# A two-layer decoder block: head and row normalisation moved from VectorE to ScalarE in the projection stage

## The chip, the cores and the metric

One core of a Trainium2 chip. The time is the device time of one execution in microseconds (us); the kernel before was run three times. The engines are TensorE (PE in the profile; its weight loads are PEld), VectorE (DVE), ScalarE (ACT), GpSimd (POOL) and the queues of SyncE (SP), which issue DMA transfers. Each engine takes its instructions in order; between engines there are semaphores only.

## The reference, cut to what matters

The input is `x`, 8 batches of 256 rows of 512 values: 2048 rows, 16 tiles of 128. Layer 0 is cross attention and a quantised feed-forward part. Layer 1 is a retention-like attention, a gated projection, and a mixture of 8 experts with the best 2 chosen per row, plus a shared expert. The change touches the part of layer 1 between its attention output `O` and the input of its experts:

```
mu = O.mean(axis=-1, keepdims=True)
var = O.var(axis=-1, keepdims=True)
Y = (O - mu) / jnp.sqrt(var + GN_EPS) * gn_gamma + gn_beta
W = jax.nn.relu(x @ wg_w)
return W * Y @ wo_w
...
x = x + _L1_xattn_ref(_layernorm(x, axis=-1), ...)
x = x + _L1_ffn_ref(_layernorm(x, axis=-1), ...)
```

Two normalisations stand here: of `O` over the four heads of a row (called "group" or "heads" below, result `y_norm`), and of the updated `x` over a row (called "row", result `xn`), whose result feeds the router and the experts. Both are (value - mean) times 1/sqrt(variance + epsilon).

## The kernel before

The program runs through its phases once: layer 0's attention (to about 90 us of the span), its feed-forward part (to about 400 us), layer 1's attention (to about 475 us), the projection stage (about 475 to 585 us), then the router, the shared expert and the expert tiles. Within the projection stage each engine has its own list of instructions, written out by hand, one step after another: `for s in range(-2, TILES + 2)` with `tile_steps(s)` on VectorE and GpSimd, nearly the same on ScalarE and SyncE. In step s VectorE works on four things at once: it normalises the heads of tile s + 2, forms the gated product of tile s + 1, adds the projected output of tile s - 2, and normalises the rows of tile s - 2. A step that lacks one of these tiles leaves that part out, so steps -2 to 1 have no row part and steps 14 to 17 have no head part; steps 2 to 13, twelve of them, have all.

The path of one tile: VectorE takes statistics of its heads (`group_stats`, `group_meanvar`), copies the mean aside and adds epsilon to the variance (`group_vareps`); GpSimd raises that to the power -1/2 (`group_deviation`); VectorE normalises (`group_normalise`, output `y_norm`, one buffer for all tiles); GpSimd multiplies by gamma and adds beta (`gamma_beta`, outputs `y_gamma` and `y`). One step later VectorE multiplies `y` by the gate `w_relu` (`gate_product`, output `z`), ScalarE writes the high half of z as f16 (`split_z`), VectorE the low half (`split_z_lo`), SyncE transposes both by DMA into `zT`, and TensorE projects them (`out_project`). Then VectorE adds the result to `x_res` (`add_output`), takes row statistics (`row_stats`, `row_meanvar`, `row_vareps_mean`), GpSimd takes the power (`row_deviation`), VectorE normalises into `xn` (`row_normalise`), ScalarE writes the high half of that (`row_high`), VectorE the low half (`row_low`, output `row_parts`), and SyncE transposes it and stores it. On TensorE a step is `gate_project(s + 1)`, `out_project(s - 1)` and the small matmuls `router_logits(s - 4)`; the last three tiles' logits come behind the first two chunks of the shared expert (`up_chunk`).

Two buffers matter for order: `y_norm`, `y_gamma`, `y` and `z` have one copy each, so tile t + 1 is written only when tile t has been read; the row buffers `xn` and `row_parts` have two.

Behind the stage VectorE computes the routing (from `rank`, line 1527), GpSimd scatters the rows by expert, and the line that TensorE waits for in the shared expert is VectorE's `hp` (line 1498), which is queued behind those steps.

Of the kernel before, what the change touches and what calls it, by code (L numbers as in the profile page):

```python
# [5 lines left out]
def build_decoder_pair(nc, x_in, ctx_in, ctxT_in, mask_in, ffn_in, scales_in, dscale_in, wh_in, whT_in, wg_in, wo_in,  # L6
# [5 lines left out]
    P = 128  # L12
# [12 lines left out]
    LN_EPS = 1e-5  # L25
# [16 lines left out]
    with ctx_stack as top:  # L42
# [32 lines left out]
        row_mean = sb(top, "row_mean", [P, TILES], F32)  # L75
# [82 lines left out]
        gn_meanvar = sb(ret, "gn_meanvar", [P, 2], F32)  # L158
        gn_mean = sb(ret, "gn_mean", [P, TILES], F32)
# [3 lines left out]
        with ExitStack() as over_products:  # L163
            sb(over_products, "end_of_down", [P, 88], F32)
            for h in (1, 2):
                v.insert(h, sb(over_products, f"v{h}", [P, TILES, P], F32))
# [113 lines left out]
        row_hi, row_lo = sem("row_hi"), sem("row_lo")  # L280
# [208 lines left out]
        def _(pool):  # L489
# [42 lines left out]
            def group_deviation(t):  # L532
                pool.wait_ge(g_vareps, t + 1)
                pool.tensor_tensor(gn_rstd[:, bass.ds(t, 1)], gn_vareps[:, bass.ds(t, 1)], minus_half[:, 0:1], ALU.pow).then_inc(g_rstd, 1)
# [8 lines left out]
            def row_deviation(t):  # L543
                pool.wait_ge(nd["vareps"], t + 1)
                pool.tensor_tensor(row_rstd[:, bass.ds(t, 1)], row_vareps[:, bass.ds(t, 1)], minus_half[:, 0:1], ALU.pow).then_inc(nd["rstd"], 1)
# [409 lines left out]
        def _(act):  # L955
# [125 lines left out]

            def row_high(t):
                act.wait_ge(nd["xn"], t + 1)
                if t >= 2:
                    act.wait_ge(row_stored[t % 2], 16 * (t // 2))
                    act.wait_ge(row_turned[t % 2], 16 * (t // 2))
                act.activation(row_parts[:, t % 2, 0, :], xn[:, t % 2, :], ACT.Copy).then_inc(row_hi, 1)

            def tile_steps(s):
                if inside(s + 1):  # L1090
                    relu_gate(s + 1)
                    split_z(s + 1)
                if inside(s - 2):
                    row_high(s - 2)
# [3 lines left out]
            for s in range(-1, TILES + 2):  # L1098
                tile_steps(s)
# [64 lines left out]
        def _(dve):  # L1164
# [244 lines left out]
            def group_meanvar(t):  # L1409
                hold(dve, g_stats, t + 1)  # L1410
                dve.bn_aggr(gn_meanvar[:], gn_stats[:]).then_inc(g_meanvar, 1)

            def group_vareps(t):
                dve.wait_ge(g_meanvar, t + 1)
                dve.tensor_copy(gn_mean[:, bass.ds(t, 1)], gn_meanvar[:, 0:1])
                dve.tensor_scalar(gn_vareps[:, bass.ds(t, 1)], gn_meanvar[:, 1:2], GN_EPS, None, ALU.add).then_inc(g_vareps, 1)

            def group_normalise(t):
                dve.wait_ge(g_rstd, t + 1)
                dve.wait_ge(g_ygamma, room(g_ygamma, t))  # L1420
                dve.tensor_scalar(y_norm[:].rearrange("p (h e) -> p h e", e=P), o_tile[:, t], gn_mean[:, bass.ds(t, 1)],
                                  gn_rstd[:, bass.ds(t, 1)], ALU.subtract, ALU.mult).then_inc(g_ynorm, 1)
# [19 lines left out]
            def row_meanvar(t):  # L1442
                hold(dve, nd["stats"], t + 1)
                dve.bn_aggr(meanvar[:, 0, :], stats[:, 0, :]).then_inc(nd["meanvar"], 1)

            def row_vareps_mean(t):
                dve.wait_ge(nd["meanvar"], t + 1)
                dve.tensor_copy(row_mean[:, bass.ds(t, 1)], meanvar[:, 0, 0:1])
                dve.tensor_scalar(row_vareps[:, bass.ds(t, 1)], meanvar[:, 0, 1:2], LN_EPS, None, ALU.add).then_inc(nd["vareps"], 1)

            def row_normalise(t):
                dve.wait_ge(nd["rstd"], t + 1)
                dve.tensor_scalar(xn[:, t % 2, :], x_res[:, t, :], row_mean[:, bass.ds(t, 1)], row_rstd[:, bass.ds(t, 1)],
                                  ALU.subtract, ALU.mult).then_inc(nd["xn"], 1)
# [6 lines left out]
            def tile_steps(s):  # L1461
                if inside(s - 2):
                    add_output(s - 2)
                if inside(s + 2):
                    group_stats(s + 2)
                if inside(s - 2):
                    row_stats(s - 2)
                if inside(s + 2):
                    group_meanvar(s + 2)
                if inside(s - 2):  # L1470
                    row_meanvar(s - 2)
                if inside(s + 2):
                    group_vareps(s + 2)
                if inside(s - 2):
                    row_vareps_mean(s - 2)
                if inside(s + 1):
                    gate_product(s + 1)
                if inside(s - 2):
                    row_normalise(s - 2)
                if inside(s + 1):  # L1480
                    split_z_lo(s + 1)
                if inside(s + 2):
                    group_normalise(s + 2)
                if inside(s - 2):
                    row_low(s - 2)
# [216 lines left out]
```

## Time and profile before

| | us |
|---|---|
| median of 3 runs | 931.65 |
| the runs | 931.92, 927.15, 931.65 |
| the profiled execution | 928.38 |
| its span (first to last instruction) | 926.6 |
| TensorE busy in the span | 823.8 (89%) |
| VectorE busy | 488.5 (53%) |
| ScalarE busy | 272.2 (29%) |
| GpSimd busy | 282.6 (31%) |
| mean granted TensorE clock, share of full speed | 0.962 |

The profiled execution is 1.8 us longer than its span and 3.3 us below the median. Shares of the whole span mix phases with different limits; what the change does is read from the projection stage. In a timeline, an instruction's start and duration stand first; durations of neighbours overlap a little, so the distance between starts is what a thing costs in a row. A bracket at the end says how long the engine had been idle before it and who released it.

### The profile page before, as it was taken

Reading aid. Unit: us, or ns where it says so; the run is one execution under the profiler, and the core shown is the slowest. Engines: PE = TensorE matmul, PEld = TensorE weight load, DVE = VectorE, ACT = ScalarE, POOL = GpSimd, SP = SyncE. Lnnn points to the kernel's source line nnn. Section 1 sums busy time; section 2 is a strip of 40 time slices with the busy share of each in tenths; the row PEclk is TensorE's granted clock in tenths of the full one; section 3 lists DMA queues with packets and bytes.
Section 4 is the critical chain, followed back from the end, with each engine's and each line's share of the span. In section 5 each row is a group of like instructions: output and inputs, shape, how many; then the busy total and the mean of one; then the engine's idle time right before and its main releaser. Section 6 shows DMA issues by size and latency. Waiting matters only on the chain. (4 is left out here: it accounts for less than half of the span.)

```text
span 926.6 us, 12792 instructions
## 1 busy us (share of the span) xinstructions
PE 823.8 (89%) x4175; PEld 437.5 (47%) x4175; DVE 488.5 (53%) x871; ACT 272.2 (29%) x438; POOL 282.6 (31%) x240
## 2 busy tenths in 40 slices
PE   4787777799999999999979998997976999999993
PEld 3455433244444444486634443543443555555551
DVE  4489679838777887553447887733220221112210
ACT  1222221224545545463102222311111332233321
POOL 1011043401001000000026773066112555555554
PEclk9989997899999999999999999998997999999998
DMA  9911013336987988678035787734999988899984
GB/s 305 364 39 64 34 69 106 69 140 195 270 249 234 247 235 251 207 239 296 1 108 116 175 193 177 250 150 189 260 397 254 131 134 131 130 132 131 136 118 59
DMA packets 190085, 161.78 MB, mean 175 GB/s; under 512 B 141264, under 2 KB 155344, under 8 KB 190032
## 3 DMA queue, kind: packets, MB, share of 16 engines
q1 hardware_dynamic: 172976, 129.31, 52.2%
q0 software_dynamic: 14944, 22.85, 12.3%
q10 hardware_dynamic: 2112, 8.91, 2.4%
q8 instruction: 34, 0.56, 0.2%
q14 instruction: 19, 0.16, 0.1%
HBM read 71.11 MB, written 57.35 MB: 139 GB/s over the span
## 5 line engine op out<-in xcount | busy, mean ns | idle before, releaser
L684 PE MATMUL bank<-xT,wq 128*128 128x512 f16 (+1 forms) x768 | 175.4, 383 | 2.6 <-DVE xT L1266 2.6
L601 POOL DMA_INDIRECT out<-xn,tail x78 | 121.1, 1553 | 117.7 <-ACT xn L1143 56.8
L903 PE MATMUL bank<-experts,xgT 128*128 x468 | 140.2, 313 | 2.5 <-DMA xgT<-sorted_x 2.1
L904 PE MATMUL bank<-experts,xgT 128*128 x468 | 140.2, 313 | 0.0
L684 PEld LDWEIGHTS bank<-xT,wq 128*128 128x128 f16 x768 | 75.7, 99 | 96.3 <-issue 4.5
L1625 DVE SCALAR_TENSOR_TENSOR th<-bank,tg 128x352 f32<-128x352 f32 x39 | 20.5, 524 | 152.0 <-ACT tg L1132 152.0
L921 PE MATMUL bank<-experts,thT 128*128 x351 | 84.1, 386 | 13.0 <-DMA thT<-th_parts 11.1
L502 POOL TENSOR_SCALAR vareps<-meanvar 128x2 f32<-128x2 f32 (+1 forms) x16 | 5.8, 361 | 291.5 <-DVE meanvar L1250 220.1
L697 PE MATMUL bank<-wq,fT_hi 128*128 128x512 f16 x192 | 76.2, 397 | 19.8 <-DVE fT_lo L1327 16.7
L697 PE MATMUL bank<-wq,fT_lo 128*128 128x512 f16 x192 | 76.3, 397 | 0.0
L848 PE MATMUL bank<-xT,sw_split 128*128 128x512 f16 (+1 forms) x288 | 65.5, 389 | 6.0 <-DVE hp L1498 6.0
L1322 DVE SCALAR_TENSOR_TENSOR fused<-bank,scales,silu 128x512 f32<-128x512 f32 x48 | 35.7, 744 | 52.3 <-issue 35.1
L903 PEld LDWEIGHTS bank<-experts,xgT 128*128 128x128 f16 x468 | 45.7, 98 | 30.2 <-issue 4.1
L921 PEld LDWEIGHTS bank<-experts,thT 128*128 128x128 f16 x351 | 34.7, 99 | 51.2 <-issue 16.2
L904 PEld LDWEIGHTS bank<-experts,xgT 128*128 128x128 f16 x468 | 45.7, 98 | 26.3
L1132 ACT ACTIVATE tg<-bank 128x352 f32<-128x352 f32 x39 | 18.1, 463 | 128.8 <-PE bank L904 128.8
L806 PE MATMUL bank<-wgo_hi,zT 128*128 128x512 f16 x128 | 43.4, 402 | 10.2 <-DMA zT<-z_parts 10.0
L1311 DVE SCALAR_TENSOR_TENSOR unit_split<-unit_f,unit_split 128x1088 f16<-128x1088 f32 x36 | 46.3, 1286 | 6.4 <-ACT unit_split L997 6.3
L1013 ACT ACTIVATE fT_hi<-fused 128x512 f16<-128x512 f32 x48 | 30.0, 624 | 67.1 <-DVE fused L1322 66.9
L848 PEld LDWEIGHTS bank<-xT,sw_split 128*128 128x128 f16 (+1 forms) x288 | 31.1, 109 | 38.7 <-DVE hp L1498 6.5
L1002 ACT ACTIVATE silu<-bank,scales 128x512 f32<-128x512 f32 x48 | 32.9, 685 | 53.2 <-PE bank L684 52.9
L997 ACT ACTIVATE unit_split<-unit_f 128x1088 f16<-128x1088 f32 x36 | 39.8, 1105 | 22.6 <-DMA unit_f<-in_experts 22.5
(195 smaller groups left out, 1268.5 us busy)
## 6 DMA issues: line engine op xcount, KB each, us to landing
unit_f<-in_experts SPq DMA_DIRECT2D x36, 544.0 KB, 4.9
split_w<-unit_split SPq DMA_DIRECT2D x36, 544.0 KB, 3.7
sorted_x<-pad_row SPq DMA_DIRECT2D x3, 3341.0 KB, 25.3
raw<-in_ffn SPq DMA_DIRECT2D x12, 768.0 KB, 4.3
experts<-split_w ACTq DMA_DIRECT2D x4, 2176.0 KB, 23.4
experts<-split_w SPq DMA_DIRECT2D x16, 272.0 KB, 3.2
experts<-split_w SPq DMA_DIRECT2D x2, 2176.0 KB, 19.0
x_res<-in_x SPq DMA_DIRECT2D x8, 512.0 KB, 9.8
```

Source lines behind the costliest of these rows:

```text
L601: pool.indirect_dma_start(o, bass.IndirectOffsetOnAxis(tail[:, i, 0:1], 0), ty[:, i % YR, half[h]], None, compute_op=ALU.add,).then_inc(t_ ...
L684: last = pe.matmul(bank[at][:], wq[:, c, (t * KC + k) * P:(t * KC + k + 1) * P], part[:, k, bass.ds(g * GW, GW)], start=(k == 0 and part i ...
L697: last = pe.matmul(bank[4 + i][:], part[:, c % FR, i * P:(i + 1) * P], wq[:, c, 2 * DIM:QW], start=(c == 0 and part is fT_hi), stop=(c == ...
L806: last = pe.matmul(bank[4 + t % 2][:], zT[:, t % 2, part * KC + k, :], w[:, 1, k, :], start=(k == 0 and n == 0), stop=(k == KC - 1 and n = ...
L848: last = pe.matmul(bank[at][0:rows, :], w1_part(w, k, t * HID + c * P, rows), part[:, k, m * GW:(m + 1) * GW], start=(k == 0 and i == 0), ...
L903: pe.matmul(bank[2 * half][:, 0:HID], rows, experts[:, home, at:at + HID], start=first, stop=end)
L904: last = pe.matmul(bank[2 * half + 1][:, 0:HID], rows, experts[:, home, at + HID:at + 2 * HID], start=first, stop=end)
L921: last = pe.matmul(bank[4][:], thT[:, half, part * 3 + c, :], block[:, :, w, 2 * HID + c * P:2 * HID + (c + 1) * P], start=(c == 0 and n = ...
L997: act.activation(unit_split[:, slot, 0, :], unit_f32[:, slot, :], ACT.Copy, scale=WS).then_inc(u_hi, 1)
L1002: act.activation(silu[:, slot, :], bank[slot][:], ACT.Silu, scale=gscale[:, c:c + 1]).then_inc(b_silu, 1)
L1311: dve.scalar_tensor_tensor(unit_split[:, slot, 1, :], unit_f32[:, slot, :], WS, unit_split[:, slot, 0, :], ALU.mult, ALU.subtract).then_in ...
L1322: dve.scalar_tensor_tensor(fused[:, c % 2, :], bank[2 + slot][:], uscale[:, c:c + 1], silu[:, slot, :], ALU.mult, ALU.mult).then_inc(b_fus ...
```

## The change

The two large normalisations, 128x512 values each, move from VectorE (subtract the mean, multiply by the inverse deviation) to ScalarE, as one activation with scale = inverse deviation and bias = -mean times inverse deviation. VectorE computes that bias in a new small instruction (`gn_shift`, `row_shift`, 128x1). The aggregates (mean, variance) are written to a place of their own for each tile, so the two small copies of the mean are gone, and the two additions of epsilon, 128x1, move from VectorE to GpSimd, each ahead of its power. ScalarE's and VectorE's order in a step change with that. The waits for free buffers move with their instructions. A pad in SBUF is smaller by what the new tables take. In the diff below the first two pieces are ScalarE's, the next two GpSimd's, the last two VectorE's.

```
+            def group_normalise(t):
+                act.wait_ge(g_shift, t + 1)
+                act.wait_ge(g_ygamma, room(g_ygamma, t))
+                act.activation(y_norm[:].rearrange("p (h e) -> p h e", e=P),
+                               ctxT[:, :, t * P:(t + 1) * P], ACT.Identity, bias=gn_shift[:, t:t + 1],
+                               scale=gn_rstd[:, t:t + 1]).then_inc(g_ynorm, 1)
+            def row_normalise(t):
+                act.wait_ge(row_shifted, t + 1)
+                act.wait_ge(row_lo, room(row_lo, t))
+                act.activation(xn[:, t % 2, :], x_res[:, t, :], ACT.Identity, bias=row_shift[:, t:t + 1],
+                               scale=row_rstd[:, t:t + 1]).then_inc(nd["xn"], 1)
...
                     split_z(s + 1)
                 if inside(s - 2):
+                    row_normalise(s - 2)
+                if inside(s + 2):
+                    group_normalise(s + 2)
+                if inside(s - 2):
                     row_high(s - 2)
...
             def group_deviation(t):
+                pool.wait_ge(g_meanvar, t + 1)
+                pool.tensor_scalar(gn_vareps[:, bass.ds(t, 1)], gn_meanvar[:, t, 1:2], GN_EPS, None, ALU.add).then_inc(g_vareps, 1)
                 pool.wait_ge(g_vareps, t + 1)
...
             def row_deviation(t):
+                pool.wait_ge(nd["meanvar"], t + 1)
+                pool.tensor_scalar(row_vareps[:, bass.ds(t, 1)], row_meanvars[:, t, 1:2], LN_EPS, None, ALU.add).then_inc(nd["vareps"], 1)
                 pool.wait_ge(nd["vareps"], t + 1)
...
+            def group_shift(t):
                 dve.wait_ge(g_rstd, t + 1)
-                dve.wait_ge(g_ygamma, room(g_ygamma, t))
-                dve.tensor_scalar(y_norm[:].rearrange("p (h e) -> p h e", e=P), o_tile[:, t], gn_mean[:, bass.ds(t, 1)],
-                                  gn_rstd[:, bass.ds(t, 1)], ALU.subtract, ALU.mult).then_inc(g_ynorm, 1)
+                dve.scalar_tensor_tensor(gn_shift[:, t:t + 1], gn_meanvar[:, t, 0:1], -1.0, gn_rstd[:, t:t + 1],
+                                         ALU.mult, ALU.mult).then_inc(g_shift, 1)
...
                     row_meanvar(s - 2)
-                if inside(s + 2):
-                    group_vareps(s + 2)
-                if inside(s - 2):
-                    row_vareps_mean(s - 2)
                 if inside(s + 1):
                     gate_product(s + 1)
+                if inside(s + 2):
+                    group_shift(s + 2)
                 if inside(s - 2):
-                    row_normalise(s - 2)
+                    row_shifts(s - 2)
                 if inside(s + 1):
                     split_z_lo(s + 1)
-                if inside(s + 2):
-                    group_normalise(s + 2)
                 if inside(s - 2):
                     row_low(s - 2)
```

VectorE's instructions of one full step of the stage before, from one row aggregate to the next step's output addition (z is the gated product, z_parts and row_parts the low halves, xn and y_norm the two normalised tiles):

```order
L1444 BN_AGGR meanvar<-stats 128x2
L1415 COPY gn_mean<-gn_meanvar 128x1
L1416 TENSOR_SCALAR gn_vareps<-gn_meanvar 128x1
L1448 COPY row_mean<-meanvar 128x1
L1449 TENSOR_SCALAR row_vareps<-meanvar 128x1
L1427 TENSOR_TENSOR z<-w_relu,y 128x512
L1453 TENSOR_SCALAR xn<-x_res,row_mean,row_rstd 128x512
L1431 TENSOR_TENSOR z_parts<-z,z_parts 128x512
L1421 TENSOR_SCALAR y_norm<-ctxT,gn_mean,gn_rstd 128x512
L1458 TENSOR_TENSOR row_parts<-xn,row_parts 128x512
L1435 SCALAR_TENSOR_TENSOR x_res<-bank,x_res 128x512
```

The same stretch of VectorE in the changed kernel:

```order
L1461 BN_AGGR row_meanvars<-stats 128x2
L1444 TENSOR_TENSOR z<-w_relu,y 128x512
L1438 SCALAR_TENSOR_TENSOR gn_shift<-gn_meanvar,gn_rstd 128x1
L1465 SCALAR_TENSOR_TENSOR row_shift<-row_meanvars,row_rstd 128x1
L1448 TENSOR_TENSOR z_parts<-z,z_parts 128x512
L1470 TENSOR_TENSOR row_parts<-xn,row_parts 128x512
L1452 SCALAR_TENSOR_TENSOR x_res<-bank,x_res 128x512
```

Six instructions are gone, two of them large, and two small ones are new; `z` now follows the row aggregate directly, and both shifts stand ahead of `z_parts`. On GpSimd one full step of the stage reads, before:

```order
L545 TENSOR_TENSOR row_rstd<-row_vareps,minus_half 128x1
L534 TENSOR_TENSOR gn_rstd<-gn_vareps,minus_half 128x1
L538 TENSOR_TENSOR y_gamma<-y_norm,gamma 128x512
L541 TENSOR_TENSOR y<-y_gamma,beta 128x512
L545 TENSOR_TENSOR row_rstd<-row_vareps,minus_half 128x1
```

and in the changed kernel:

```order
L549 TENSOR_SCALAR row_vareps<-row_meanvars 128x1
L551 TENSOR_TENSOR row_rstd<-row_vareps,minus_half 128x1
L536 TENSOR_SCALAR gn_vareps<-gn_meanvar 128x1
L538 TENSOR_TENSOR gn_rstd<-gn_vareps,minus_half 128x1
L542 TENSOR_TENSOR y_gamma<-y_norm,gamma 128x512
L545 TENSOR_TENSOR y<-y_gamma,beta 128x512
```

Each power has an addition ahead of it. On ScalarE a full step of the stage was:

```order
L1074 ACTIVATE w_relu<-bank 128x512
L1080 ACTIVATE z_parts<-z 128x512
L1087 ACTIVATE row_parts<-xn 128x512
L1074 ACTIVATE w_relu<-bank 128x512
L1080 ACTIVATE z_parts<-z 128x512
```

and is now:

```order
L1080 ACTIVATE w_relu<-bank 128x512
L1086 ACTIVATE z_parts<-z 128x512
L1098 ACTIVATE xn<-x_res,row_shift,row_rstd 128x512
L1091 ACTIVATE y_norm<-ctxT,gn_shift,gn_rstd 128x512
L1106 ACTIVATE row_parts<-xn 128x512
```

The two normalisations stand between the high half of z and the high half of xn. No function table load is added, and TensorE's and SyncE's orders are as before.

## Rows read from the trace of the kernel before

**Rows 1.** Windows: engine times in the stage (windows; us, busy, instruction counts, clock, DMA).
```profile
510.00:520.00 10.00, 10.00 (x69) 4.88 (x68) 9.23 (x26) 2.70 (x6) 6.91 (x6) 1.00 0.73 170
...
530.00:540.00 10.00, 9.51 (x55) 4.15 (x53) 8.79 (x26) 3.13 (x6) 7.20 (x8) 1.00 0.90 202
...
560.00:570.00 10.00, 7.07 (x38) 2.90 (x37) 8.18 (x22) 2.78 (x5) 5.63 (x6) 0.83 0.75 185
```

**Rows 2.** Timeline of VectorE, one step (start us, us, engine, line, operation, idle).
```profile
514.52 0.69 DVE L1427 TENSOR_TENSOR z<-w_relu,y 128x512 f32<-128x512 f32 x1 [0.30 <-POOL y L541]
...
515.91 0.69 DVE L1431 TENSOR_TENSOR z_parts<-z,z_parts 128x512 f16<-128x512 f32 x1 [0.24 <-ACT z_parts L1080]
516.52 0.54 DVE L1421 TENSOR_SCALAR y_norm<-ctxT,gn_mean,gn_rstd 128x512 f32<-128x512 f32 x1
516.98 0.68 DVE L1458 TENSOR_TENSOR row_parts<-xn,row_parts 128x512 f16<-128x512 f32 x1
...
519.60 0.18 DVE L1444 BATCH_NORM_AGGREGATE meanvar<-stats 128x2 f32<-128x6 f32 x1
...
520.34 0.69 DVE L1427 TENSOR_TENSOR z<-w_relu,y 128x512 f32<-128x512 f32 x1 [0.30 <-POOL y L541]
```

**Rows 3.** Timeline of GpSimd in the same step.
```profile
514.37 0.55 POOL L545 TENSOR_TENSOR row_rstd<-row_vareps,minus_half 128x1 f32<-128x1 f32 x1
514.89 0.82 POOL L534 TENSOR_TENSOR gn_rstd<-gn_vareps,minus_half 128x1 f32<-128x1 f32 x1
517.14 1.65 POOL L538 TENSOR_TENSOR y_gamma<-y_norm,gamma 128x512 f32<-128x512 f32 x1 [1.43 <-DVE y_norm L1421]
518.96 1.27 POOL L541 TENSOR_TENSOR y<-y_gamma,beta 128x512 f32<-128x512 f32 x1 [0.17 <-issue]
```

**Rows 4.** Timeline of GpSimd, a step that has no row part.
```profile
488.86 1.26 POOL L538 TENSOR_TENSOR y_gamma<-y_norm,gamma 128x512 f32<-128x512 f32 x1 [2.21 <-DVE y_norm L1421]
```

**Rows 5.** Timeline of GpSimd, adds of epsilon, alone and beside VectorE.
```profile
8.50 0.24 POOL L502 TENSOR_SCALAR vareps<-meanvar 128x2 f32<-128x2 f32 x1 [6.52 <-DVE meanvar L1173]
...
72.36 0.77 POOL L502 TENSOR_SCALAR vareps<-meanvar 128x2 f32<-128x2 f32 x1 [10.06 <-DVE meanvar L1173]
```

**Rows 6.** Timeline of GpSimd, one quantising subtraction.
```profile
153.94 3.82 POOL L518 TENSOR_TENSOR wq<-raw,expo 128x1536 f16<-128x1536 f32 x1 [6.98 <-DVE raw L1238]
```

**Rows 7.** Timeline of VectorE in that same time.
```profile
155.82 2.50 DVE L1327 TENSOR_TENSOR fT_lo<-fused,fT_hi 128x512 f16<-128x512 f32 x1 [0.69 <-ACT fT_hi L1013]
```

**Rows 8.** Source view of line 1327 (duration ns min/median/max).
```profile
L1327 DVE TENSOR_TENSOR fT_lo<-fused,fT_hi x48: 681/684/2701, 122.6 to 392.8; 128x512 f16<-128x512 f32 x48
```

**Rows 9.** Groups of ScalarE (busy us, mean ns, idle before, releaser).
```profile
L1143 ACT ACTIVATE xn<-bank,tail 128x512 f32<-128x512 f32 x39 | 26.8, 687 | 21.6 <-PE bank L921 21.6
...
L1043 ACT ACTIVATE v<-bank 128x512 f32<-128x512 f32 x16 | 9.6, 598 | 8.2 <-PE bank L728 8.2
```

**Rows 10.** Timeline of VectorE, start of the stage.
```profile
476.31 0.18 DVE L1411 BATCH_NORM_AGGREGATE gn_meanvar<-gn_stats 128x2 f32<-128x6 f32 x1
...
480.83 0.69 DVE L1427 TENSOR_TENSOR z<-w_relu,y 128x512 f32<-128x512 f32 x1 [1.70 <-POOL y L541]
...
497.08 0.69 DVE L1427 TENSOR_TENSOR z<-w_relu,y 128x512 f32<-128x512 f32 x1 [0.52 <-POOL y L541]
```

**Rows 11.** Timeline of VectorE, end of the stage.
```profile
566.83 0.69 DVE L1427 TENSOR_TENSOR z<-w_relu,y 128x512 f32<-128x512 f32 x1 [0.65 <-POOL y L541]
...
578.05 0.69 DVE L1458 TENSOR_TENSOR row_parts<-xn,row_parts 128x512 f16<-128x512 f32 x1 [0.69 <-ACT row_parts L1087]
...
582.66 0.69 DVE L1458 TENSOR_TENSOR row_parts<-xn,row_parts 128x512 f16<-128x512 f32 x1 [0.70 <-ACT row_parts L1087]
...
587.73 0.28 DVE L1527 TENSOR_SCALAR rank<-bank 128x128 f32<-128x128 f32 x1
```

**Rows 12.** Timeline of TensorE, its longest gap before an output projection here.
```profile
566.48 0.61 PE L806 MATMUL bank<-wgo_hi,zT 128*128 128x512 f16 x1 [2.80 <-DMA zT<-z_parts]
```

**Rows 13.** Waits of TensorE from 575 to 720 us (us, times, longest).
```profile
PE bank L848 <- DVE hp L1498: 6.0, 1, 6.0
```

More of the change, by code:

```diff
@@ L74, in build_decoder_pair @@
         router_lo = sb(top, "router_lo", [P, KC, EXPERTS], F16)
-        row_mean = sb(top, "row_mean", [P, TILES], F32)
+        row_meanvars = sb(top, "row_meanvars", [P, TILES, 2], F32)
+        row_shift = sb(top, "row_shift", [P, TILES], F32)
         row_vareps = sb(top, "row_vareps", [P, TILES], F32)
@@ L157, in build_decoder_pair @@
         gn_stats = sb(ret, "gn_stats", [P, 6], F32)
-        gn_meanvar = sb(ret, "gn_meanvar", [P, 2], F32)
-        gn_mean = sb(ret, "gn_mean", [P, TILES], F32)
+        gn_meanvar = sb(ret, "gn_meanvar", [P, TILES + 1, 2], F32)
+        gn_shift = sb(ret, "gn_shift", [P, TILES], F32)
         gn_vareps = sb(ret, "gn_vareps", [P, TILES], F32)
@@ L163, in build_decoder_pair @@
         with ExitStack() as over_products:
-            sb(over_products, "end_of_down", [P, 88], F32)
+            sb(over_products, "end_of_down", [P, 56], F32)
             for h in (1, 2):
@@ L279, in build_decoder_pair @@
         d_y_ps, d_acc = sem("d_y_ps", 2 * GT), sem("d_acc", GT)
-        row_hi, row_lo = sem("row_hi"), sem("row_lo")
+        row_hi, row_lo = sem("row_hi"), sem("row_lo", 2)
+        g_shift, row_shifted = sem("g_shift"), sem("row_shifted")
         row_stored, row_turned = ([sem(f"row_{n}{i}") for i in range(2)] for n in ("stored", "turned"))
@@ L1097, in _ @@
             act.activation(router_hi[:], router_f32[:], ACT.Copy, scale=WS).then_inc(d_router_hi, 1)
-            for s in range(-1, TILES + 2):
+            for s in range(-2, TILES + 2):
                 tile_steps(s)
@@ L1410, in group_meanvar @@
                 hold(dve, g_stats, t + 1)
[L1411 to L1418, printed above, removed]
+                dve.bn_aggr(gn_meanvar[:, t, :], gn_stats[:]).then_inc(g_meanvar, 1)
+            def group_shift(t):
                 dve.wait_ge(g_rstd, t + 1)
-                dve.wait_ge(g_ygamma, room(g_ygamma, t))
-                dve.tensor_scalar(y_norm[:].rearrange("p (h e) -> p h e", e=P), o_tile[:, t], gn_mean[:, bass.ds(t, 1)],
-                                  gn_rstd[:, bass.ds(t, 1)], ALU.subtract, ALU.mult).then_inc(g_ynorm, 1)
+                dve.scalar_tensor_tensor(gn_shift[:, t:t + 1], gn_meanvar[:, t, 0:1], -1.0, gn_rstd[:, t:t + 1],
+                                         ALU.mult, ALU.mult).then_inc(g_shift, 1)
             def gate_product(t):
@@ L1443, in row_meanvar, with row_shifts @@
                 hold(dve, nd["stats"], t + 1)
[L1444 to L1451, printed above, removed]
+                dve.bn_aggr(row_meanvars[:, t, :], stats[:, 0, :]).then_inc(nd["meanvar"], 1)
+            def row_shifts(t):
                 dve.wait_ge(nd["rstd"], t + 1)
-                dve.tensor_scalar(xn[:, t % 2, :], x_res[:, t, :], row_mean[:, bass.ds(t, 1)], row_rstd[:, bass.ds(t, 1)],
-                                  ALU.subtract, ALU.mult).then_inc(nd["xn"], 1)
+                dve.scalar_tensor_tensor(row_shift[:, t:t + 1], row_meanvars[:, t, 0:1], -1.0, row_rstd[:, t:t + 1],
+                                         ALU.mult, ALU.mult).then_inc(row_shifted, 1)
             def row_low(t):
```

## The prediction, made before the changed kernel was run

> **What bounds the kernel now.** I read the windows over the projection stage first, then the timelines of VectorE and GpSimd in it, then TensorE's waits behind it. In the middle of the stage TensorE is busy 10.00 of 10 us, but also VectorE is 9.23 of 10, ScalarE only 2.70 [rows 1]. That invites the reading that VectorE is short of time. The timelines say something narrower. The gated product z starts at 514.52 and again at 520.34, a step of 5.82 us, and twice in it VectorE stands idle: 0.30 us for GpSimd's y and 0.24 for ScalarE's half of z [rows 2]. So the step is a ring over engines, each link the release of the next: z to z_parts 1.39, to y_norm 0.61, to y_gamma 0.62, y_gamma itself 1.65, a gap of 0.17, y 1.27, and 0.11 until the next z [rows 2, 3]; these add up to 5.82. TensorE needs nearly as much: where its early backlog is used up it is busy 9.51 of 10 us [rows 1], so 0.951 x 5.82 = about 5.5 us per step is its floor. At the stage's end the row part of the last tiles goes on alone, and the routing steps on VectorE (rank, 587.73 [rows 11]) wait for it. They matter: TensorE later stands idle 6.0 us for hp, which is queued behind them [rows 13]. A us lost on VectorE's and GpSimd's path to rank is thus a us of the kernel.
>
> **The shared path of VectorE and GpSimd.** The terms below need one behaviour. The same y_gamma takes 1.26 us in a step without row part [rows 4] and 1.65 in a full one, where row_parts, a VectorE operation with two inputs from SBUF, has started 0.16 us ahead of it [rows 2, 3]. The other way round it is worse: fT_lo takes 0.684 us in the median [rows 8], but 2.50 us when it starts at 155.82 [rows 7] inside a GpSimd subtraction that ends at 153.94 + 3.82 = 157.76 [rows 6]; it ends 0.56 us after that. The one that starts second waits for the first. GpSimd's 128x1 powers do not hold z up: z starts 0.15 us into one and keeps its 0.69 [rows 2, 3].
> The Trainium skill (page "SBUF — State Buffer", section "Who interferes with whom") says that a VectorE instruction with two SBUF inputs contends with a GpSimd one that reads SBUF, and that issue order decides who blocks. By that rule the sum is the one I forecast; by the windows' plain busy shares alone it would be the last rival. The rows just named agree with the rule.
>
> **The change part by part.** Per full step:
> - VectorE loses y_norm (0.46 us from its start to the next [rows 2]), xn, of the same size, 0.46, and four 128x1 instructions; the time from the row aggregate at 519.60 to z at 520.34 is 0.74, of which 0.30 is idle, so the four cost about 0.35. It gains two 128x1 shifts; I take 0.18 each, spaced 0.10, as the aggregate of the same kind takes 0.18 [rows 2]. Net 1.1 us off VectorE, real but off an engine that waits.
> - ScalarE gains two activations. No row has one with two per-partition operands. A plain 128x512 one takes 0.598, one with a scale per partition 0.687 [rows 9], so 0.09 per operand: 0.598 + 0.18 = 0.78. Bounds 0.60 and 0.87. The second starts 0.09 before the first's end, so costs 0.69. ScalarE has the room, but both lie on the path: y_gamma waits for them.
> - GpSimd gains two additions. A 128x2 one takes 0.24 alone and 0.77 beside VectorE [rows 5]; I take 0.23 for 128x1 alone, bounds 0.10 and 0.77. Each adds a hop of 0.09 to its power. The powers keep 0.55 [rows 3].
> - TensorE and SyncE keep their orders; nothing there is charged, while the floor of 5.5 stays below the step.
>
> Now the step after, as a ring, from the end of the row aggregate. (1) GpSimd's row addition starts 0.09 later, but z was issued 0.08 before the aggregate's end and runs to 0.61 after it, so the addition (second) takes 0.23 + 0.44 = 0.67: 0.76 so far. (2) hop and power 0.64. (3) group addition 0.19, since it starts 0.04 before the power's end. (4) hop and power 0.64. (5) hop 0.03 and two shifts 0.28. (6) hop 0.04 and xn on ScalarE 0.78. (7) y_norm 0.69. (8) hop 0.08 (as 517.06 to 517.14 [rows 2, 3]) and y_gamma 1.27. (9) ScalarE's row_parts half ends some 0.5 us after y_norm, so VectorE's row_parts now starts inside y_gamma and waits for it: it ends 0.56 after it. (10) output addition, both statistics, both aggregates: from row_parts' end at 517.66 to the aggregate's end at 519.78, 2.12 [rows 2]. Sum: 0.76 + 0.64 + 0.19 + 0.64 + 0.31 + 0.82 + 0.69 + 1.35 + 0.56 + 2.12 = 8.08 us against 5.82. So 2.26 more.
> What has become late is GpSimd: before, its two powers ran while VectorE did z, z_parts and y_norm, and cost nothing; now four operations, two shifts and two activations stand in a line between y and y_gamma, and GpSimd's row addition must wait for VectorE's aggregate.
> There are 12 full steps, z at 497.08 to z at 566.83 [rows 10, 11]: 12 x 2.26 = 27.1; the first and the last close the ring only in part (about 0.3 each): +26.5.
> The steps without row part: from the aggregate 476.49 to the first z 480.83 is 4.34 [rows 10]; after, 0.09 + 0.23 + 0.09 + 0.55 + 0.03 + 0.18 + 0.04 + 0.78 + 0.08 + 1.27 + 0.17 + 1.27 + 0.11 = 4.89: +0.55. The next three steps take (497.08 - 480.83)/3 = 5.42; after, the ring from y's end: additions, powers and waits for z 1.27 in all, 0.03 + 0.18 shift, 0.04 + 0.78 y_norm, 0.08 + 1.27 + 0.17 + 1.27 = 5.09: 3 x -0.33 = -1.0. Together -0.4.
> The end: row steps alone take 578.05 to 582.66 = 4.61 [rows 11]. Each gains hop and addition 0.32, a shift with its hop 0.21 and 0.23 for xn (0.78 for 0.55), loses two small ones (0.22): +0.54; with step 14 and the two and a half such steps +2.7. From the last row_parts to rank is now 587.73 - 583.35 = 4.38, of which some 0.5 is TensorE's chunk being later than VectorE; that slack takes 0.5: +2.3.
> Sum: 26.5 - 0.4 + 2.3 = 28.4. The profiled execution of before is 928.38 (span 926.6 and 1.8 around it), so 956.8; it lies 3.3 below the median 931.65, from which it would be 960. I say 958.
>
> The Trainium skill (page "ScalarE: Activation LUTs", section "Rules for kernel authors") advises VectorE, not ScalarE, for plain additions and multiplications. Taken as a price of the operation alone, by this kernel's 0.54 against about 0.78 on ScalarE, that is 2 x 0.24 x 12 = 6 us slower, about 937. The order around it is worth more than the operation.
>
> **The rivals.**
> A. No blocking where it is new. If row_parts doesn't wait for y_gamma, and the row addition not for z, (8) and (9) shrink from 1.91 to 0.53 + 0.04 + 0.69 = 1.26 and (1) by 0.44: 8.08 - 0.65 - 0.44 = 7.0. GpSimd's own ring (0.19 + 0.64 + 0.19 + 0.64 + 0.31 + 0.82 + 0.69 + 1.35 + 0.17 + 1.27 = 6.27) stays below. Then 12 x 1.18 = 14.2, less 0.4, and 2 for the end: +16, 944. For: z isn't held up by a power. Against: rows 6 to 8.
> B. TensorE's clock becomes the bound. After a gap of 2.80 us the first matmul takes 0.61 [rows 12], and the granted clock of those 10 us is 0.83 [rows 1], so part of them was at 1.2 GHz. In steps of 8.1 us TensorE has a gap of 2.6 in each. At 1.2 GHz throughout, its 5.5 us would be 11: up to 12 x 2.9 = 35 more, 990. Against: a TensorE that is busy throughout gets 2.4 GHz here [rows 1], and even 2 us lost behind each gap leave 7.5, under 8.1. A loss of a few us at the end is possible, 960 to 965.
> C. The relief counts (the other side). If VectorE's own work sets the pace, the 1.1 us off it bring the step down to TensorE's 5.5: 12 x -0.3 = -4 and -1 at the start, 923 to 927. For: 9.23 of 10 busy. Against: the idle 0.30 before each z, whose releaser is GpSimd. It decides in this direction only if the line y to next y through GpSimd falls below 5.82; unblocked it is 6.27, so its small operations and two activations would have to cost 0.45 less than their rows.
> D. The small operations are cheaper than thought (additions 0.10, activations 0.60): 8.08 - 0.36 - 0.26 = 7.5, +20, 949.
>
> **How the numbers follow.** Forecast with its sizes 66%, D 10%, A 11%, B 7%, C 4%, the rest (no change that can be told) 2%. A measurement of this kernel tells about 0.5% from no change. The range goes down to A's 944 and up to a part of B: 943 to 969. Slower by over 0.5%: 94%; within 0.5% 3%; faster 3%.
>
> **What would show it.** In the profile after: z to z about 8.1 us in full steps and 5.1 in the first three; row_parts on VectorE about 1.3 us long, ending 0.56 after y_gamma; y_gamma 1.27 instead of 1.65, y about 1.6; the row addition about 0.7 with the releaser VectorE's aggregate; xn and y_norm on ScalarE at 0.78; TensorE with gaps of 2 to 3 us in each step; the wait for hp behind the stage still there. Steps of 7 us with row_parts at 0.69 would be A; TensorE without gaps at a low clock B; steps of 5.5 C. If z came every 5.8 us, the ring as I closed it would be wrong.

## The result, and the profile after

The changed kernel takes 960.85 us (median of 4 runs, 958.9 to 961.76), the kernel before 931.78 (4 runs, 927.15 to 933.25): 29 us more, ratio 1.0322 with a 95% interval of 1.029 to 1.0354. The profiled execution took 961.76, its span is 960.0.

The windows of the same three stretches as in [rows 1], in the same columns:

```profile
510.00:520.00 10.00, 6.82 (x41) 2.81 (x40) 6.73 (x13) 3.19 (x6) 6.44 (x8) 1.00 0.53 120
...
530.00:540.00 10.00, 7.53 (x39) 3.11 (x37) 5.12 (x13) 3.73 (x7) 6.06 (x9) 0.83 0.60 148
...
560.00:570.00 10.00, 8.84 (x44) 3.73 (x45) 6.67 (x16) 3.15 (x5) 5.53 (x8) 0.83 0.57 128
```

In the first of these windows VectorE went from 9.23 to 6.73 busy us of 10, ScalarE from 2.70 to 3.19, and TensorE, which had no gap there, is busy for 6.82. The relief is there; nobody used it.

One full step, VectorE's timeline (start us, us, engine, line, operation, idle before and its releaser), which answers to [rows 2]:

```profile
537.33 0.69 DVE L1444 TENSOR_TENSOR z<-w_relu,y 128x512 f32<-128x512 f32 x1
539.72 0.16 DVE L1438 SCALAR_TENSOR_TENSOR gn_shift<-gn_meanvar,gn_rstd 128x1 f32<-128x1 f32 x1 [1.70 <-POOL gn_rstd L538]
...
539.87 0.68 DVE L1448 TENSOR_TENSOR z_parts<-z,z_parts 128x512 f16<-128x512 f32 x1
542.06 1.34 DVE L1470 TENSOR_TENSOR row_parts<-xn,row_parts 128x512 f16<-128x512 f32 x1 [1.50 <-ACT row_parts L1106]
...
545.34 0.18 DVE L1461 BATCH_NORM_AGGREGATE row_meanvars<-stats 128x2 f32<-128x6 f32 x1
545.45 0.69 DVE L1444 TENSOR_TENSOR z<-w_relu,y 128x512 f32<-128x512 f32 x1
```

And GpSimd's, which answers to [rows 3]:

```profile
537.49 0.61 POOL L549 TENSOR_SCALAR row_vareps<-row_meanvars 128x1 f32<-128x1 f32 x1 [1.08 <-DVE row_meanvars L1461]
538.18 0.56 POOL L551 TENSOR_TENSOR row_rstd<-row_vareps,minus_half 128x1 f32<-128x1 f32 x1
538.82 0.22 POOL L536 TENSOR_SCALAR gn_vareps<-gn_meanvar 128x1 f32<-128x1 f32 x1
539.12 0.57 POOL L538 TENSOR_TENSOR gn_rstd<-gn_vareps,minus_half 128x1 f32<-128x1 f32 x1
541.58 1.27 POOL L542 TENSOR_TENSOR y_gamma<-y_norm,gamma 128x512 f32<-128x512 f32 x1 [1.90 <-ACT y_norm L1091]
543.02 1.50 POOL L545 TENSOR_TENSOR y<-y_gamma,beta 128x512 f32<-128x512 f32 x1 [0.17 <-issue]
```

The step z to z is 545.45 - 537.33 = 8.12 us, where it was 5.82. Read along it: the row addition starts 0.09 behind the aggregate before it (which ends at 537.40) and takes 0.61, since z is running (started just ahead of a z, at 497.01, it takes 0.22); four small operations end at 539.69; VectorE waited 1.70 us for them and does two shifts; y_gamma starts at 541.58; row_parts starts inside it, takes 1.34 for 0.69 and ends at 543.40, 0.55 after y_gamma; statistics follow, until the next aggregate ends at 545.52. y_gamma itself is back at 1.27 from 1.65, and y rose to 1.50. No z waits for y inside the full steps any more: z has no bracket, the ring closes through the row aggregate.

ScalarE's two normalisations in the first full step, from its timeline:

```profile
499.40 0.81 ACT L1098 ACTIVATE xn<-x_res,row_shift,row_rstd 128x512 f32<-128x512 f32 x1 [1.00 <-DVE row_shift L1465]
500.12 0.80 ACT L1091 ACTIVATE y_norm<-ctxT,gn_shift,gn_rstd 128x512 f32<-128x512 f32 x1
```

The steps without row part, to be read beside [rows 10]:

```profile
476.81 0.18 DVE L1434 BATCH_NORM_AGGREGATE gn_meanvar<-gn_stats 128x2 f32<-128x6 f32 x1
...
481.89 0.69 DVE L1444 TENSOR_TENSOR z<-w_relu,y 128x512 f32<-128x512 f32 x1 [2.81 <-POOL y L545]
...
497.04 0.70 DVE L1444 TENSOR_TENSOR z<-w_relu,y 128x512 f32<-128x512 f32 x1 [0.86 <-POOL y L545]
```

And the end of the stage, beside [rows 11], with TensorE's waits behind it (us, times, longest), beside [rows 13]:

```profile
593.78 0.69 DVE L1444 TENSOR_TENSOR z<-w_relu,y 128x512 f32<-128x512 f32 x1
...
607.22 0.69 DVE L1470 TENSOR_TENSOR row_parts<-xn,row_parts 128x512 f16<-128x512 f32 x1 [1.54 <-ACT row_parts L1106]
...
612.37 0.69 DVE L1470 TENSOR_TENSOR row_parts<-xn,row_parts 128x512 f16<-128x512 f32 x1 [1.54 <-ACT row_parts L1106]
...
616.96 0.28 DVE L1535 TENSOR_SCALAR rank<-bank 128x128 f32<-128x128 f32 x1
```

```profile
PE bank L927 <- DMA thT<-th_parts: 18.5, 1, 18.5
PE bank L854 <- DVE hp L1506: 3.4, 1, 3.4
PE bank L821 <- DMA xT<-row_parts: 3.0, 1, 3.0
```

The table sets the parts of the stage side by side, each a difference of two starts in these rows and those of before (the first stretch counts from the end of the aggregate). Tiles 0 to 15 have their z in turn, so the fourth z is tile 3's, where the full steps begin.

| stretch | before, us | after, us | difference | forecast |
|---|---|---|---|---|
| first heads' aggregate (end) to first z | 4.34 | 4.90 | +0.56 | +0.55 |
| first to fourth z | 16.25 | 15.15 | -1.10 | -1.0 |
| fourth to last z, 12 full steps | 69.75 | 96.74 | +26.99 | +26.5 |
| last z to rank | 20.90 | 23.18 | +2.28 | +2.3 |
| sum | | | +28.7 | +28.4 |

The medians differ by 29.1. The two profiled executions differ by 33.4: 0.5 ahead of the stage, 28.7 in it and 4.2 behind rank. The profiled execution of before is at the low end of its runs and that of after is the slowest of its four, so most of these 4 us need not be the change's. Where they come from stays open. TensorE waits 18.5 us there for a transpose of the first expert tiles, 11.1 in the kernel before and 10 to 14 in the experiments below; but one of these (the heads' statistics one tile earlier) takes as long from rank to the end, 343 us, with a wait of 10.7.

### The profile page after: what moved, and what is told of

Its sections match the earlier page's. It is cut to its first block and busy times, and to the rows that moved or that the text cites. A ratio compares the mean times of both kernels' runs of the same rounds, so it can differ in the third digit from the quotient of the medians.

```text
span 960.0 us, 12809 instructions
## 1 busy us (share of the span) xinstructions
PE 830.2 (86%) x4175; PEld 438.9 (46%) x4175; DVE 479.3 (50%) x807; ACT 297.4 (31%) x470; POOL 293.7 (31%) x272
## 5 line engine op out<-in xcount | busy, mean ns | idle before, releaser
L927 PE MATMUL bank<-experts,thT 128*128 x351 | 83.9, 385 | 20.5 <-DMA thT<-th_parts 18.5
L1633 DVE SCALAR_TENSOR_TENSOR th<-bank,tg 128x352 f32<-128x352 f32 x39 | 20.5, 525 | 148.8 <-ACT tg L1155 148.8
L703 PE MATMUL bank<-wq,fT_hi 128*128 128x512 f16 x192 | 75.7, 394 | 20.5 <-DVE fT_lo L1350 17.8
L854 PE MATMUL bank<-xT,sw_split 128*128 128x512 f16 (+1 forms) x288 | 67.5, 397 | 3.4 <-DVE hp L1506 3.4
L812 PE MATMUL bank<-wgo_hi,zT 128*128 128x512 f16 x128 | 46.8, 431 | 26.5 <-DVE x_res L1452 20.9
L1350 DVE TENSOR_TENSOR fT_lo<-fused,fT_hi 128x512 f16<-128x512 f32 x48 | 41.4, 862 | 9.1 <-ACT fT_hi L1019 9.1
```

Source lines behind the costliest of these rows:

```text
L703: last = pe.matmul(bank[4 + i][:], part[:, c % FR, i * P:(i + 1) * P], wq[:, c, 2 * DIM:QW], start=(c == 0 and part is fT_hi), stop=(c == ...
L812: last = pe.matmul(bank[4 + t % 2][:], zT[:, t % 2, part * KC + k, :], w[:, 1, k, :], start=(k == 0 and n == 0), stop=(k == KC - 1 and n = ...
L854: last = pe.matmul(bank[at][0:rows, :], w1_part(w, k, t * HID + c * P, rows), part[:, k, m * GW:(m + 1) * GW], start=(k == 0 and i == 0), ...
L927: last = pe.matmul(bank[4][:], thT[:, half, part * 3 + c, :], block[:, :, w, 2 * HID + c * P:2 * HID + (c + 1) * P], start=(c == 0 and n = ...
L1350: dve.tensor_tensor(fT_lo[:, c % FR, :], fused[:, c % 2, :], fT_hi[:, c % FR, :], ALU.subtract).then_inc(b_flo, 1)
```

## The experiments

Each kernel was timed against the kernel before on the same chip. "Step" is z to z in the middle of the stage. The ratios have 95% intervals.

**The additions of epsilon back on VectorE** (from the changed kernel)

```
-                pool.wait_ge(g_meanvar, t + 1)
-                pool.tensor_scalar(gn_vareps[:, bass.ds(t, 1)], gn_meanvar[:, t, 1:2], GN_EPS, None, ALU.add).then_inc(g_vareps, 1)
...
-                pool.wait_ge(nd["meanvar"], t + 1)
-                pool.tensor_scalar(row_vareps[:, bass.ds(t, 1)], row_meanvars[:, t, 1:2], LN_EPS, None, ALU.add).then_inc(nd["vareps"], 1)
...
                     row_meanvar(s - 2)
+                if inside(s + 2):
+                    group_vareps(s + 2)
+                if inside(s - 2):
+                    row_vareps_add(s - 2)
```

> The changed kernel with the two additions of epsilon back on VectorE, each behind its aggregate; both normalisations stay on ScalarE. Theory (a ring through GpSimd, with the one that starts second on the shared SBUF path waiting): in each full step the row addition, its hop and its wait for z go (0.61 + 0.09), and the group addition with its hop (0.22 + 0.09), but the first power now waits for z instead; full step 7.7 us against 8.12, and about 22 us over the kernel before, 954. Rival 'small operations on GpSimd are the cost': most of the 29 us goes with them, step below 6.5. Rival 'ScalarE operations alone': no change against the changed kernel, 961.

Measured: 950.54 us, 1.0219 (1.0197 to 1.0241); step 7.57. GpSimd's timeline:

```profile
540.22 0.95 POOL L547 TENSOR_TENSOR row_rstd<-row_vareps,minus_half 128x1 f32<-128x1 f32 x1 [1.26 <-DVE row_vareps L1438]
```

The first power takes 0.95 instead of 0.56, as it now is the one that starts beside z: the wait moves to the next operation. The step is 0.13 us shorter than expected, and the total 20.5 us over the kernel before where 22 were expected. About 9 of the 29 us go with the additions; they are not the main cost.

**Only the additions moved, normalisations on VectorE** (from the changed kernel; y_norm goes back in the same way as xn)

```
-                act.activation(xn[:, t % 2, :], x_res[:, t, :], ACT.Identity, bias=row_shift[:, t:t + 1],
-                               scale=row_rstd[:, t:t + 1]).then_inc(nd["xn"], 1)
...
+                dve.tensor_scalar(xn[:, t % 2, :], x_res[:, t, :], row_meanvars[:, t, 0:1], row_rstd[:, bass.ds(t, 1)],
+                                  ALU.subtract, ALU.mult).then_inc(nd["xn"], 1)
```

> Only the additions of epsilon are moved to GpSimd and the aggregates written in place; both normalisations stay on VectorE as before. Theory: GpSimd's four small operations take longer than VectorE's z, z_parts halves, so y_norm is a little late: full step 6.1 against 5.82, 4 us over the kernel before (936). row_parts starts ahead of y_gamma again: row_parts 0.69, y_gamma about 1.65, y 1.27. Rival 'small operations on GpSimd are the cost': above 945.

Measured: 932.44 us, 1.0028 (1.0014 to 1.0041); step 6.03. VectorE's timeline:

```profile
540.72 0.70 DVE L1428 TENSOR_TENSOR z<-w_relu,y 128x512 f32<-128x512 f32 x1 [0.55 <-POOL y L545]
541.87 0.55 DVE L1449 TENSOR_SCALAR xn<-x_res,row_meanvars,row_rstd 128x512 f32<-128x512 f32 x1 [0.45 <-POOL row_rstd L551]
```

xn now waits 0.45 us for GpSimd, and the step is 0.21 longer. By themselves the additions cost 0.3%; in the changed kernel, where nothing covers them, about 9 us. Parts that share a ring don't add up.

**row_parts' low half with one input from SBUF** (from the changed kernel)

```
-                dve.tensor_tensor(row_parts[:, t % 2, 1, :], xn[:, t % 2, :], row_parts[:, t % 2, 0, :], ALU.subtract)
+                dve.scalar_tensor_tensor(row_parts[:, t % 2, 1, :], bank[6][:], 0.0, xn[:, t % 2, :], ALU.mult, ALU.mult)
```

> The changed kernel with row_parts' low half written by an operation of the same length that reads one input from PSUM and one from SBUF, instead of two from SBUF; it writes zeros in place of the low half. Theory: it no longer waits for y_gamma (0.68 instead of 1.34, though it still starts inside y_gamma), y is 1.27 instead of 1.50; full step 7.4 us against 8.12, total about 9 us under the changed kernel, 952. Rival (row_parts is long for another reason, such as ScalarE's late half or SBUF writes): it stays at 1.34 and the step at 8.12.

Measured: 950.72 us, 1.0219 (1.019 to 1.0249), 2 runs; step 7.46. VectorE's timeline and then GpSimd's:

```profile
539.60 0.69 DVE L1444 TENSOR_TENSOR z<-w_relu,y 128x512 f32<-128x512 f32 x1
...
544.33 0.69 DVE L1470 SCALAR_TENSOR_TENSOR row_parts<-bank,xn 128x512 f16<-128x512 f32 x1 [1.50 <-ACT row_parts L1106]
...
547.07 0.69 DVE L1444 TENSOR_TENSOR z<-w_relu,y 128x512 f32<-128x512 f32 x1
```

```profile
543.85 1.27 POOL L542 TENSOR_TENSOR y_gamma<-y_norm,gamma 128x512 f32<-128x512 f32 x1 [1.90 <-ACT y_norm L1091]
545.29 1.26 POOL L545 TENSOR_TENSOR y<-y_gamma,beta 128x512 f32<-128x512 f32 x1 [0.17 <-issue]
```

This kernel leaves out the low half of xn. row_parts starts 0.48 us into y_gamma in both kernels. With two SBUF inputs it takes 1.34, with one of them from PSUM 0.69, and y falls from 1.50 to 1.27. Beside the input only the kind of the operation differs, scalar_tensor_tensor for tensor_tensor, and rows of the kernel before say that the kind is not what counts:

```profile
154.38 0.74 DVE L1322 SCALAR_TENSOR_TENSOR fused<-bank,scales,silu 128x512 f32<-128x512 f32 x1
...
346.75 1.28 DVE L1311 SCALAR_TENSOR_TENSOR unit_split<-unit_f,unit_split 128x1088 f16<-128x1088 f32 x1
```

```profile
346.69 2.81 POOL L504 TENSOR_TENSOR rstd<-vareps,minus_half 128x4 f32<-128x4 f32 x1
```

The first, with one input in PSUM, keeps its 0.74 inside the GpSimd subtraction of [rows 6] in which fT_lo waits [rows 7]. The second is of the same kind but has both inputs in SBUF, and beside it and the fT_lo that follows a GpSimd power takes 2.81 us, where one of the same size takes 1.04 at 138.43. So it is the second input from SBUF that shares a path with GpSimd. Its price in the changed kernel is 0.66 us a step, about 8 of the 29 us (20.7 over the kernel before are left).

**row_parts' low half one step later**

```
                 if inside(s + 1):
                     split_z_lo(s + 1)
-                if inside(s - 2):
-                    row_low(s - 2)
+                if inside(s - 3):
+                    row_low(s - 3)
...
-            for s in range(-2, TILES + 2):
+            for s in range(-2, TILES + 3):
```

> The changed kernel with row_parts' low half of a tile done one step later, right behind z_parts' low half, while GpSimd waits for ScalarE; so output addition and statistics no longer stand behind a row_parts that waits for y_gamma. Theory: VectorE leaves the ring and GpSimd's own ring is left: full step 6.7 us (two additions, two powers with their waits for z, two shifts, two activations, y_gamma, y), about 12 us over the kernel before, 944. Rival 'GpSimd and ScalarE durations alone make 8.1': no change, 961.

Measured: 945.44 us, 1.0163 (1.0136 to 1.0189), 2 runs; step 6.77 in most, 6.79 in the one shown. VectorE's timeline:

```profile
537.93 0.70 DVE L1444 TENSOR_TENSOR z<-w_relu,y 128x512 f32<-128x512 f32 x1 [1.12 <-POOL y L545]
...
540.78 0.69 DVE L1470 TENSOR_TENSOR row_parts<-xn,row_parts 128x512 f16<-128x512 f32 x1
...
544.72 0.70 DVE L1444 TENSOR_TENSOR z<-w_relu,y 128x512 f32<-128x512 f32 x1 [1.13 <-POOL y L545]
```

z waits for y again (1.12 us), so VectorE's chain is out of the ring, as the theory has it, and row_parts takes 0.69. The step fits, and with 15.4 us over the kernel before the total is 3 us above the 12 expected. They come at the stage's end: from the last z to rank it is 25.98 us, where the changed kernel takes 23.18. SyncE's timeline shows one reason: the transpose of z for the last tile, ready at 580.66, is issued only at 583.73, behind the row transpose that the later low half had released:

```profile
581.29 1.23 SPq L446 DMA_TRANSPOSE xT<-row_parts  x1
...
583.73 1.24 SPq L441 DMA_TRANSPOSE zT<-z_parts  x1
```

**The same, with SyncE's row transposes one step later**

```
-            for s in range(-1, TILES + 2):
+            for s in range(-1, TILES + 3):
+                if inside(s - 3):
+                    turn_normalised(s - 3)
                 if inside(s + 1):
                     turn_z(s + 1)
-                if inside(s - 2):
-                    turn_normalised(s - 2)
```

> As the run named low half later, but SyncE issues the row transposes one step later too, so that the transpose of z no longer stands behind one that waits for the later low half. Open there: a full step of 6.77 explains 12 of its 15 to 16 us over the kernel before. Theory: the rest was z's transpose, held in SyncE's queue, which made the last output projections late: now step 6.75 and 12 us over the kernel before, 943. Rival (the rest is something else behind the stage): no change, 945.5.

Measured: 943.54 us, 1.015 (1.0116 to 1.0183); step 6.77. The total is the expected one, but the interval overlaps the last kernel's, so the 1.9 us are not shown. From the last z to rank its trace takes 25.08 us, 0.9 less. The end is still late: VectorE waits 2.63 us for the last output projection, until 590.35.

The row transpose now stands ahead of z's in the queue, and z's goes out at 582.68, still 2.6 us after it is ready. So the queue's part in that remainder is seen, its size is not settled.

**Only y_norm on ScalarE** (from the kernel with the additions back on VectorE)

```
-                if inside(s - 2):
-                    row_shifts(s - 2)
+                if inside(s - 2):
+                    row_normalise(s - 2)
...
+                dve.tensor_scalar(xn[:, t % 2, :], x_res[:, t, :], row_meanvars[:, t, 0:1], row_rstd[:, bass.ds(t, 1)],
+                                  ALU.subtract, ALU.mult).then_inc(nd["xn"], 1)
```

> Only y_norm goes to ScalarE; xn stays on VectorE and the additions of epsilon too, aggregates in place, VectorE's order otherwise that of the changed kernel. Theory: row_parts still starts inside y_gamma and waits, and VectorE's statistics come behind it: full step 7.0 us, about 11 us over the kernel before, 942. Rival 'each part adds its own cost' (the changed kernel's 29 us less what the additions gave back, 10.3, halved between the two activations): about 9 to 10 us, so close; the step's row_parts tells them apart, 1.3 us by the theory, 0.69 by the rival.

Measured: 939.54 us, 1.0083 (1.0054 to 1.0113), 3 runs; step 6.80.

```profile
539.80 1.34 DVE L1466 TENSOR_TENSOR row_parts<-xn,row_parts 128x512 f16<-128x512 f32 x1 [0.35 <-ACT row_parts L1096]
```

row_parts takes 1.34, as the theory says, and not the rival's 0.69. The total is 8.1 us over the kernel before, 3 under the theory, and does not speak against the rival's 9 to 10; the step tells more.

Undone one after the other, the parts take these shares of the step's 2.30 us: the additions 0.55 (8.12 to 7.57), xn on ScalarE 0.77 (to 6.80), y_norm on ScalarE 0.98 (to 5.82, with the copies of the mean). They hold for this order only: the additions alone cost 0.21 above.

**Only the aggregates in place** (beside the kernel before)

```
-                dve.bn_aggr(gn_meanvar[:], gn_stats[:]).then_inc(g_meanvar, 1)
+                dve.bn_aggr(gn_meanvar[:, t, :], gn_stats[:]).then_inc(g_meanvar, 1)
...
-                dve.tensor_copy(gn_mean[:, bass.ds(t, 1)], gn_meanvar[:, 0:1])
```

The row aggregate and its mean are changed alike.

> Only the aggregates are written in place and the two small copies of the mean dropped; normalisations and additions stay on VectorE as before. Theory: VectorE waited 0.30 us for y in each step anyway, so the freed 0.15 is wait; full step stays 5.82, no change (within 0.3%). Rival 'VectorE's own work sets the pace': 12 x 0.15, 2 us faster.

Measured: 930.25 us, 0.998 (0.9961 to 0.9999); step 5.82.

```profile
543.99 0.69 DVE L1432 TENSOR_TENSOR z<-w_relu,y 128x512 f32<-128x512 f32 x1 [0.36 <-POOL y L543]
```

The step is the same, and the wait for y is longer, 0.36 where it was 0.30 [rows 2]: the time saved on the copies goes into waiting. The ratio is at the edge of no change.

**y_norm on ScalarE, and the low half before z.** This uses what the runs had shown: y_norm may leave VectorE if nothing with two SBUF inputs starts inside y_gamma ahead of the statistics.

```
                 if inside(s - 2):
                     row_vareps_add(s - 2)
+                if inside(s - 3):
+                    row_low(s - 3)
                 if inside(s + 1):
                     gate_product(s + 1)
...
-                if inside(s - 2):
-                    row_low(s - 2)
```

> Heads normalised by ScalarE, rows by VectorE, additions on VectorE, aggregates in place, and row_parts' low half done one step later, between the row aggregate and z, where VectorE used to wait for y; SyncE's row transposes follow one step later, ahead of z's. Theory: row_parts starts inside y there and waits for it a little, but ahead of a z that waits for y as well, so the ring keeps y_gamma 1.27, y 1.27, and y_norm no longer waits for z_parts: full step 5.6 us, about 4.5 us faster than the kernel before, 926. Rival 'moving to ScalarE costs in itself': slower than before.

It is made to the kernel with only y_norm on ScalarE; SyncE's loop is changed as in the one above.

Measured: 923.07 us, 0.9912 (0.9887 to 0.9938); step 5.39, where 5.6 was expected. VectorE's timeline, GpSimd's, a window, and ScalarE's w_relu:

```profile
539.05 0.89 DVE L1466 TENSOR_TENSOR row_parts<-xn,row_parts 128x512 f16<-128x512 f32 x1
539.87 0.68 DVE L1440 TENSOR_TENSOR z<-w_relu,y 128x512 f32<-128x512 f32 x1
540.99 0.16 DVE L1434 SCALAR_TENSOR_TENSOR gn_shift<-gn_meanvar,gn_rstd 128x1 f32<-128x1 f32 x1 [0.44 <-POOL gn_rstd L536]
...
541.53 0.68 DVE L1444 TENSOR_TENSOR z_parts<-z,z_parts 128x512 f16<-128x512 f32 x1
```

```profile
538.13 1.27 POOL L543 TENSOR_TENSOR y<-y_gamma,beta 128x512 f32<-128x512 f32 x1 [0.17 <-issue]
539.36 1.00 POOL L547 TENSOR_TENSOR row_rstd<-row_vareps,minus_half 128x1 f32<-128x1 f32 x1
540.33 0.63 POOL L536 TENSOR_TENSOR gn_rstd<-gn_vareps,minus_half 128x1 f32<-128x1 f32 x1
542.08 1.27 POOL L540 TENSOR_TENSOR y_gamma<-y_norm,gamma 128x512 f32<-128x512 f32 x1 [1.12 <-ACT y_norm L1087]
```

```profile
510.00:520.00 10.00, 10.00 (x69) 4.88 (x68) 8.98 (x24) 4.29 (x8) 7.96 (x8) 1.00 0.99 199
```

```profile
543.77 0.60 ACT L1076 ACTIVATE w_relu<-bank 128x512 f32<-128x512 f32 x1 [1.25 <-PE bank L799]
549.25 0.60 ACT L1076 ACTIVATE w_relu<-bank 128x512 f32<-128x512 f32 x1 [1.34 <-PE bank L799]
```

The low half is held up by y here (0.89 for 0.69), where z would wait for y in any case; y_gamma and y both take 1.27. y_norm runs on ScalarE as soon as the power is there, beside z_parts on VectorE.

TensorE has no gap left in the window. w_relu, which waits for TensorE's gate projection, comes every 5.48 us, so that is what TensorE needs for a step. z comes every 5.39, and its one wait on VectorE's side is the 0.44 for gn_rstd: it lives on TensorE's head start, for w_relu is ready 0.89 us ahead of the z at 545.26 and 0.79 ahead of the next. So a shorter ring would gain little more.

This kernel is faster than both, than the kernel before by 0.9%. Of these 8.3 us its trace shows 5.6 between the first heads' aggregate and rank (105.66 for 111.24); where the rest lies is not shown.

**The heads' statistics one tile earlier on top**

> As the run named low before z, with the heads' statistics, addition and power done one tile earlier, so that y_norm of the next tile needs nothing from GpSimd that is late. Theory: GpSimd's own work (two powers, y_gamma, y) and TensorE's 5.5 us are then the floor: full step 5.4 to 5.5 us, the start 0.6 us later, 4 to 6 us faster than the kernel before, 925. Rival: equal to low before z, since TensorE sets the pace in both.

```
-                if inside(s + 2):
-                    group_stats(s + 2)
+                if s == -2:
+                    group_stats(0)
+                    group_meanvar(0)
+                    group_vareps(0)
+                if inside(s + 3):
+                    group_stats(s + 3)
```

The aggregate, the addition and the power are moved alike. Measured: 923.43 us, 0.9902 (0.988 to 0.9924), step 5.31; not told apart from the last one. In its trace the last two steps from z to z are 5.42 and 5.48 us, TensorE's pace: there VectorE has used up the head start. That TensorE's pace is why the total stays the same is the likely reading, not a shown one.

**The low half before z, all on VectorE**

> Both normalisations and the additions stay on VectorE, only the low half of row_parts is done one step later between the row aggregate and z, with SyncE's order as in the run named low before z. It tells what of that run's gain (0.9%) is the order and what is y_norm on ScalarE. Theory: the ring still goes z, z_parts, y_norm on VectorE, so y_norm is as late as before; y_gamma falls from 1.65 to 1.27 but row_parts between aggregate and z holds z up a little: full step 5.7 to 5.9, no change. Rival 'the order alone is the gain': step 5.4, 923.

The edit is the one of the kernel with the low half before z, made to the kernel with only the aggregates in place.

Measured: 930.93 us, 1.0008 (0.9992 to 1.0023); step 5.78.

```profile
537.68 0.68 DVE L1432 TENSOR_TENSOR z<-w_relu,y 128x512 f32<-128x512 f32 x1
...
539.67 0.54 DVE L1426 TENSOR_SCALAR y_norm<-ctxT,gn_meanvar,gn_rstd 128x512 f32<-128x512 f32 x1
...
543.47 0.68 DVE L1432 TENSOR_TENSOR z<-w_relu,y 128x512 f32<-128x512 f32 x1
```

y_norm still stands behind z_parts, 1.99 us after z. So neither the order alone (no change) nor y_norm on ScalarE alone (0.8% slower) brings the gain; the two together do.

## Why the prediction was right, and where its terms were off

- What bounds the kernel: right. A ring with idle time in it, not VectorE's work. That a us lost on it is a us of the kernel fits the totals: 28.7 in the stage, 29.1 between the medians.
- The blocking on the shared path: right, and shown by the run with one input from PSUM, whose step of 7.46 is what rival A's term for row_parts gives (8.08 - 0.65 = 7.43). By the rule of the Trainium skill (page "SBUF — State Buffer", section "Who interferes with whom"), which the prediction leaned on, a second input from SBUF is what counts; the trace agrees, 1.34 against 0.69.
- The size of a full step: forecast 8.08, measured 8.12. So close a sum is in part luck, as terms were off in both directions and cancelled. The row addition took 0.61 for 0.67, the two shifts with their hop 0.26 for 0.31. The group addition costs 0.30 with the gap ahead of it, not 0.19: it starts 0.08 behind the power's end (538.82, after 538.18 + 0.56), where the forecast let it start 0.04 ahead of it. An activation with two per-partition operands took 0.81 for 0.78. y took 1.50 for "about 1.6", off the ring.
- The start (+0.56 for +0.55, -1.10 for -1.0) and the end (+2.28 for +2.3): right. A row step alone takes 5.15 (607.22 to 612.37), 0.54 more, as forecast.
- The total: forecast 958, measured 960.85. The forecast was put between the profiled execution of before and the median; with the median alone it would have been 960. That choice was the larger part of the miss.
- TensorE: a gap in each step, as forecast, but not always of 2 to 3 us. It waits ahead of each output projection for VectorE's x_res, from 0.79 us (at 544.15) to 2.47 (at 536.03), and 5.08 at the last but one. The windows from 510 to 590 show 5.6 to 9 busy us of 10, and a granted clock of 0.83 in two of them, so part of those ran at 1.2 GHz. It never became the bound: VectorE's output addition waits for it nowhere in the stage. Its floor of about 5.5 us a step came out at 5.48 in the kernel with the low half before z.
- The wait for hp behind the stage: still there, but 3.4 us and not 6.0, since TensorE also waits 3.0 us for the last row transpose ahead of the logits, an effect that the prediction's last term took in only as slack.
- The rivals: A (no blocking) falls by row_parts at 1.34 and the run with one input from PSUM; B by the missing waits for TensorE; C by the step of 8.12; D by the durations, 0.22 and 0.81.

## What to carry to other kernels

An engine that is 92% busy isn't the bound if it waits once per turn: close the ring of releases first, and count what a moved operation puts into it, hops included. Moving work to a free engine paid off here only together with an order that keeps the other shared resource (the path of VectorE and GpSimd) out of the ring. Of small operations on GpSimd the place in the order decides, not the duration alone: the same two additions cost 2.4 us under cover and 9 without.

## What the runs showed of the hardware that was not expected

- A 128x1 addition on GpSimd takes 0.22 us and a 128x1 power 0.56. A VectorE operation with two SBUF inputs that starts inside such a power keeps its time, z its 0.69 us [rows 2, 3], and unit_split its 1.28 at 346.75 inside a 128x4 power; one that starts inside a 128x512 operation ends 0.55 us after it. Small GpSimd operations suffer from the shared path (0.61 for 0.22, 0.95 for 0.56) but do not hold it.
- The wait goes to whichever GpSimd operation comes next: with the addition gone from behind z, the power behind it took 0.95.
